# Attention scores of all heads at once as 32-row tiles in four banks, and pieces of the shared expert inside the routing

### What is the reference?

```python
x = x + L0_attn(layernorm(x), ...)      # 16 blocks of 128 tokens, D = 256, 16 heads of 16
x = x + L0_xattn(ctx, ctx, layernorm(x), ssm_kernel, D, 8)   # long convolution
x = x + L0_ffn(layernorm(x), ...)       # top-1 of 8 experts, plus one shared expert
x = x + L1_attn(layernorm(x), ...)
x = x + L1_xattn(layernorm(x), ctx, mask)
x = x + L1_ffn(layernorm(x), ...)
# attention, per block of 128 tokens and per head:
#   scores = q k^T / sqrt(16); probs = softmax(scores); out = probs v
# layer 0 then applies w_o; the shared expert is (silu(x wg) * (x wu)) wd
```

### What was edited?

All sixteen heads of a tile are scored at once: eight matmuls of 32 rows and 256 columns, one row group to each of four banks. A row group of 32 holds two heads in each half, so the keys are masked in pairs; the weight columns of Q and K are reordered on the host for it. Q, K and V of the next tile are made in the score banks 0, 1 and 2, each behind the subtraction that empties it, and the order of the work changes on all engines; the input of a tile is transposed one tile ahead, not two. In the expert stage, seven of the 16 pieces of the shared expert go into the routing loop, half a piece per tile, and the routing is unrolled on the scalar and vector engines.

```diff
 
-            S, T, O, M, X, QV, K = ps[0:2], ps[2], ps[3], ps[4], ps[5], ps[6], ps[7]
+            S, T, O, M, X = ps[0:4], ps[4], ps[5], ps[6], ps[7]
+            Q, K, V = S[0], S[1], S[2]
             OT = O
-            S2 = psum[:, 0:1024].rearrange("p (h k) -> p h k", k=P)
+            S2 = [psum[:, g * 1024:(g + 1) * 1024].rearrange("p (h k) -> p h k", k=P) for g in range(2)]
             prob2 = [work[:, g * 1024:(g + 1) * 1024] for g in range(2)]
...
-            def pe_scores(pe, t, u, g):
-
-                wait(pe, s["sub"], 2 * B + 2 * t + g)
-                for k in range(2):
-                    rows = slice(64 * k, 64 * k + 64)
-                    mm = pe.matmul(S[k], qT[u][rows, g, :], kTm[u][rows, g, :], start=True, stop=True)
+            def pe_scores(pe, t, u):
+
+                pe.wait_ge(s["q_sb"], 2 * B + 2 * (t + 1))
+                pe.wait_ge(s["k_sb"], 2 * B + 2 * (t + 1))
+                pe.wait_ge(s["v_sb"], B + t + 1)
+                wait(pe, s["sub"], 2 * B + 2 * t)
+                for c in range(KT):
+                    for i in range(GR):
+                        rows = slice(32 * i, 32 * i + 32)
+                        mm = pe.matmul(S[i][:, c * 2 * P:(c + 1) * 2 * P], qT[u][rows, c, :],
+                                       kTm[u][rows, c, :], start=True, stop=True, skip_group_check=True)
                 mm.then_inc(s["s_ps"], 1)
...
-                wait(pe, s["v_sb"], B + t)
+                wait(pe, s["sub"], 2 * B + 2 * t - 1)
...
-            def pe_v(pe, t, u):
...
+                wait(pe, s["sub"], 2 * B + 2 * t - 1)
...
+                wait(pe, s["sub"], 2 * B + 2 * t)
...
                 if there(t):
-                    pe.wait_ge(s["q_sb"], 2 * B + 2 * (t + 1))
-                    pe.wait_ge(s["k_sb"], 2 * B + 2 * (t + 1))
-                    pe_scores(pe, t, u, 0)
-                if there(t + 1):
-                    pe_q(pe, t + 1, 1 - u)
+                    pe_scores(pe, t, u)
                 if there(t - 1):
                     pe_turn(pe, t - 1, 1 - u, 2)
-                wait(pe, f.xnT, f.base_T + upto(t + 2))
                 if layer == 0:
-                    wait(pe, s["attT"], 2 * upto(t - 2))
-                follow("pe", pe, t, u, 0, X=X, KO=M)
-                if there(t + 1):
-                    pe_k(pe, t + 1, 1 - u)
+                    follow("pe", pe, t - 1, 1 - u, "X read")
+                    if there(t + 1):
+                        wait(pe, s["attT"], 2 * (t - 2))
+                        front_transpose(pe, f, t + 1, 1 - u, X)
+                    if there(t - 2):
+                        pe_att_turn(pe, t - 2)
+                else:
+                    wait(pe, f.xnT, f.base_T + upto(t + 1))
+                    follow("pe", pe, t, u, 0, X=X, KO=M)
                 if there(t - 1):
                     pe_turn(pe, t - 1, 1 - u, 3)
-                if layer == 0 and there(t - 2):
-                    follow("pe", pe, t, u, "X read")
-                    pe_att_turn(pe, t - 2, upto(t + 2))
-                follow("pe", pe, t, u, 1, X=X, KO=M)
-
-                if there(t):
-                    pe_scores(pe, t, u, 1)
-                if there(t - 1):
-                    pe_pv(pe, t - 1, 1 - u)
-                if there(t + 1):
-                    pe_v(pe, t + 1, 1 - u)
-                if there(t):
-                    pe_turn(pe, t, u, 0)
-                if there(t + 2):
-                    if layer == 0:
-                        wait(pe, s["attT"], 2 * (t - 1))
-                    follow("pe", pe, t, u, "X read")
-                    front_transpose(pe, f, t + 2, u, X)
                 if layer == 0 and there(t - 2):
                     if isinstance(t, int) and t == 2:
                         pe.wait_ge(w_o_loaded, 16)
                     pe_out(pe, t - 2)
-                if there(t):
-                    pe_turn(pe, t, u, 1)
+                if layer == 1:
+                    follow("pe", pe, t, u, 1, X=X, KO=M)
+                    if there(t + 1):
+                        follow("pe", pe, t, u, "X read")
+                        front_transpose(pe, f, t + 1, 1 - u, X)
+                if there(t - 1):
+                    pe_pv(pe, t - 1, 1 - u)
+                if there(t + 1):
+                    pe_q(pe, t + 1, 1 - u)
+                    pe_k(pe, t + 1, 1 - u)
+                if there(t):
+                    pe_turn(pe, t, u, 0)
                 if there(t - 1):
                     pe_o_turn(pe, t - 1)
+                if there(t + 1):
+                    pe_v(pe, t + 1, 1 - u)
+                if layer == 0:
+                    wait(pe, s["attT"], 2 * upto(t - 1))
+                    wait(pe, f.xnT, f.base_T + upto(t + 2))
+                    follow("pe", pe, t, u, 0, X=X, KO=M)
+                if there(t):
+                    pe_turn(pe, t, u, 1)
                 follow("pe", pe, t, u, 3, X=X, KO=M)
...
             def act_body(act, t, u, i):
 
+                if there(t - 1):
+                    act_copy(act, t - 1, 2)
+                if layer == 0:
+                    if there(t - 2):
+                        act.wait_ge(s["attT_ps"], t - 1)
+                    if there(t + 1):
+                        front_copy(act, f, t + 1, 1 - u, X, s["v_ps"], B + t)
+                    if there(t - 2):
+                        act_attT(act, t - 2)
+                else:
+                    follow("act", act, t, u, 1, X=X)
+                if there(t - 1):
+                    act_copy(act, t - 1, 3)
+                if layer == 1 and there(t + 1):
+                    front_copy(act, f, t + 1, 1 - u, X, s["v_ps"], B + t)
+                if there(t):
+                    act_exp(act, t, 0)
+                if there(t - 1):
+                    act_oT(act, t - 1)
                 if there(t + 1):
                     act_q(act, t + 1, 1 - u)
-                if there(t - 1):
-                    act_copy(act, t - 1, 2)
-                follow("act", act, t, u, 1, X=X)
-                if there(t - 1):
-                    act_copy(act, t - 1, 3)
-                if there(t):
-                    act_exp(act, t, 0)
-                if layer == 0 and there(t - 2):
-                    act_attT(act, t - 2)
+                if there(t):
+                    act_exp(act, t, 1)
+                    act_copy(act, t, 0)
                 if there(t + 1):
                     act_v(act, t + 1, 1 - u)
-                if there(t - 1):
-                    act_oT(act, t - 1)
-                if there(t):
-                    act_copy(act, t, 0)
-                if there(t + 2):
-                    front_copy(act, f, t + 2, u, X, s["v_ps"], B + t + 1)
-                if there(t):
-                    act_exp(act, t, 1)
+                if layer == 0:
+                    follow("act", act, t, u, 1, X=X)
+                if there(t):
                     act_copy(act, t, 1)
                 follow("act", act, t, u, 3, X=X)
...
+                dve.wait_ge(s["s_ps"], B + t + 1)
+                dve.tensor_reduce(m, S2[g], AX.X, ALU.max).then_inc(s["mx"], 1)
...
                         kTm[u][:, c, :].rearrange("p (e k) -> p e k", k=P),
-                        K[:, c * P:(c + 1) * P].unsqueeze(1).broadcast_to([P, GH, P]),
-                        bias[:, 2 + c:3 + c], of_head.unsqueeze(2).broadcast_to([P, GH, P]),
+                        K[:, c * P:(c + 1) * P].unsqueeze(1).broadcast_to([P, 2, P]),
+                        bias[:, 2 + c:3 + c], of_head.unsqueeze(2).broadcast_to([P, 2, P]),
...
                 follow("dve", dve, t, u, 0, KO=M)
                 if there(t):
                     dve_softmax(dve, t, 0)
-                if layer == 0 and there(t - 3):
-                    dve_x(dve, t - 3)
+                    dve_softmax(dve, t, 1)
                 if there(t + 2):
                     front_stats(dve, f, t + 2, u)
                 if there(t + 1):
                     dve_keys(dve, t + 1, 1 - u)
+                follow("dve", dve, t, u, 1, KO=M)
+                if layer == 0 and there(t - 2):
+                    dve_x(dve, t - 2)
+                if there(t - 1):
+                    dve_att(dve, t - 1)
+                follow("dve", dve, t, u, 2, KO=M)
                 if there(t + 2):
                     front_xn(dve, f, t + 2, u)
-                follow("dve", dve, t, u, 2, KO=M)
-                follow("dve", dve, t, u, 1, KO=M)
-                if there(t):
-                    dve_softmax(dve, t, 1)
                 follow("dve", dve, t, u, "2 end", KO=M)
-                if there(t - 1):
-                    dve_att(dve, t - 1)
                 follow("dve", dve, t, u, 3, KO=M)
...
 
 
             DOWN_FIRST = 8
+            def pe_half(pe, n, p, kt):
+                c, k = p // 2, p % 2
+                if kt == 0:
+                    pe.wait_ge([s["sh_silu"], s["sh_h"]][k], 2 * n + c + 1)
+                    if p == 0:
+                        pe.wait_ge(f.xnT, f.base_T + 4 * n + 4)
```

(126 more changed lines are left out.)

### What does the profiler show before the change?

One profiled execution on the slowest core, in us unless ns is written; L12 is line 12 of the kernel. 1 busy time (PEld: TensorE's weight loads), 2 busy tenths in 40 slices (PEclk: granted clock), 3 DMA queues, 4 the chain that ended last, 5 costly groups with the idle time before them and its releaser, 6 DMA issues. The chain is left out here.

```text
span 794.7 us, 15141 instructions
## 1 busy us (share of the span) xinstructions
PE 671.0 (84%) x4162; PEld 451.0 (57%) x4163; DVE 562.8 (71%) x1180; ACT 375.9 (47%) x828; POOL 329.1 (41%) x642
## 2 busy tenths in 40 slices
PE   5999999979999799988998878999998668916665
PEld 4677777744444485466776656766776423304444
DVE  5888888855999873234223888888888556459995
ACT  3566666650000021244231446556556446679993
POOL 2123222244767343401113552233332368658883
PEclk9999999998999857999999899999999879966667
DMA  8905000001232000264531130000000000000011
GB/s 306 386 2 181 1 0 0 1 1 24 51 45 52 14 0 34 86 201 134 147 108 59 54 106 2 1 1 0 0 0 2 0 2 0 0 0 2 0 53 53
DMA packets 27336, 41.92 MB, mean 53 GB/s; under 512 B 3520, under 2 KB 22608, under 8 KB 26400
## 3 DMA queue, kind: packets, MB, share of 16 engines
q1 hardware_dynamic: 23808, 31.14, 13.0%
q0 software_dynamic: 3488, 10.28, 3.6%
HBM read 31.15 MB, written 10.26 MB: 52 GB/s over the span
## 5 line engine op out<-in xcount | busy, mean ns | idle before, releaser
L216 POOL TENSOR_TENSOR var_eps<-mv,powers 128x1 f32<-128x1 f32 x96 | 19.1, 199 | 221.9 <-DVE mv L211 221.0
L301 PE MATMUL ps<-ident,work 128*128 128x128 f32 x512 | 78.7, 276 | 19.1 <-ACT wide L433 19.0
L654 PE MATMUL ps<-ctxT,small 128*128 128x512 f32 x192 | 85.0, 603 | 1.5 <-ACT xnT_all L630 0.8
L433 ACT COPY wide<-ps 128x512 f32<-128x512 f32 x128 | 75.5, 590 | 22.1 <-PE ps L301 22.0
L500 DVE TENSOR_REDUCE work<-ps 128x8 f32<-128x1024 f32 x64 | 78.0, 1218 | 6.7 <-PE ps L294 5.6
L503 DVE TENSOR_TENSOR work<-ps,work 128x1024 f32<-128x1024 f32 x64 | 78.4, 1225 | 5.3
L294 PE MATMUL ps<-wide,work 64*128 64x512 f32 x256 | 73.2, 648 | 8.5 <-DVE work L503 7.9
L301 PEld LDWEIGHTS ps<-ident,work 128*128 128x128 f32 x512 | 58.6, 141 | 34.7 <-issue 18.4
L428 ACT ACTIVATE work<-work 128x1024 f32<-128x1024 f32 x64 | 68.3, 1067 | 10.6 <-DVE work L503 10.3
L693 POOL TENSOR_TENSOR ctxT<-xn_all 128x1024 f32 (+1 forms) x32 | 59.9, 1893 | 25.8 <-PE ps L654 25.8
L654 PEld LDWEIGHTS ps<-ctxT,small 128*128 128x128 f32 x192 | 36.8, 193 | 47.4 <-issue 44.9
(11 more groups left out here) (191 smaller groups left out, 1531.3 us busy)
## 6 DMA issues: line engine op xcount, KB each, us to landing
wide<-in_expert_gu SPq DMA_DIRECT2D x1, 4096.0 KB, 21.0
small<-hank SPq DMA_DIRECT2D x32, 128.0 KB, 3.8
sorted_x<-small POOLq DMA_DIRECT2D x1, 2944.0 KB, 10.5
work<-sorted_x SPq DMA_DIRECT2D x23, 128.0 KB, 2.0
sorted_y<-work POOLq DMA_DIRECT2D x23, 128.0 KB, 2.4
xn_all<-in_ctx_rev_t SPq DMA_DIRECT2D x1, 2048.0 KB, 10.9
wide<-in_expert_d SPq DMA_DIRECT2D x1, 2048.0 KB, 25.2
xn_all<-in_ffn_w SPq DMA_DIRECT2D x2, 1024.0 KB, 6.2
```

Source lines behind the costliest of these rows:

```text
L301: mm = pe.transpose(T[:, h * P:(h + 1) * P], prob[r][:, h * P:(h + 1) * P], ident)
L433: act.copy(probT[r], T).then_inc(s["pT"], 1)
L654: mm = pe.matmul(ps[4 * u + o], toep[u][:, c, lt * P:(lt + 1) * P], kv[u][:, c, half * 512:(half + 1) * 512], start=(c == 1 - lt), stop=(c ...
```

### How long did it take before?

| | |
|---|---|
| median of 3 runs | 795.08 us (794.5 to 797.13) |
| profiled execution: time, span | 796.4 us, 794.7 us |
| busy PE / DVE / ACT / POOL | 671.0 / 562.8 / 375.9 / 329.1 us |
| mean granted clock of the tensor engine | 0.913 of full speed |

### Did it help?

The edit saved 2.6% of the run time.

The changed kernel takes 775.60 us (median of 4, 772.45 to 778.37) against 796.11 us of the kernel before, run beside it: a ratio of 0.9742, 95% interval 0.9698 to 0.9786, so 20.5 us faster. The prediction said 774 us. The profiled execution has a span of 770.6 us at a mean granted clock of 0.928.

What follows compares the result with a forecast made beforehand. The tensor engine was taken to set the pace in layer 0's attention, with neither engine full in layer 1. 795 - 13 (attention) - 8 (expert stage) = 774 us, 8 in 10 between 757 and 794 us.

Steps and rivals of the forecast that it cites:

- The row tiles run side by side: Attention scores: four row tiles of 32 rows with half the keys take about one burst of 1.13 us.
- The new waits: Attention: all sixteen heads scored before the first maximum, next Q, K, V behind 1.23 us subtractions; only 0.4 us credited per tile.
- the 1.05 us per tile: Attention scores: one burst instead of two of 1.13 us removes some 1.05 us of tensor work per tile.
- neither was full there: Layer 1's attention: tensor and vector engines busy 45.93 and 43.36 of 50.00 us.
- the 0.7 us that the prediction named: Attention's masked keys: 256 columns instead of 512 save the vector engine about 0.7 of 1.39 us per pair.
- until the scatter and its load bound the slots there is room for about 8 us: Expert stage: seven pieces moved into routing free 12.4 us behind it, about 8 us usable if the clock comes up.

### Why was the prediction right in the total and in the size of the attention's gain, and wrong in the expert stage?

**What made the kernel faster.** Mainly the new attention: it makes a tile's scores in one burst of 1.15 us on the tensor engine, with four row tiles side by side, instead of two bursts of 1.13 us, and the masked keys in 0.88 us on the vector engine instead of 1.39 us. The attention part alone gave a ratio of 0.9848, about 12 us (14.6 us by the medians, 796.79 to 782.17), and the seven pieces moved into the routing alone 0.9944, about 4.5 us; together the change gave 20.5 us (0.9742). That the tensor time of the scores counts is shown by issuing the scores twice in the changed kernel: 0.86 us more per tile on the tensor engine made a tile 0.87 us longer in layer 0 and 0.98 us longer in layer 1, and the kernel took 801.86 us, slower than before the change. The time of the masked keys counts too: made twice, they brought the kernel to 795.11 us. These two runs add work to the new order and cost 27 and 19 us, more together than the attention gained. No run tried the new scores, the smaller masking or the new order by itself, so how the gain divides among them is not shown.

**The row tiles run side by side.** The prediction took this from the pairs of 64 rows, and it held. Two instructions of one piece of the shared expert stream 512 columns in 0.87 us (15.70 us for 36); the scores of a tile are four times as many columns and would, by this estimate, take 3.5 us one after the other. The next work starts after 1.08 us, so 3.2 times faster. The Trainium skill, TensorEngine Tiling (Array Packing), section Theoretical Speedup, gives up to 4 times for a dimension of 32 or less, and its section Restrictions and Gotchas says that different row tiles can't use the same PSUM bank at the same time; the speedup agrees with this trace, and no run here tried two row tiles in one bank.

**The new waits cost most of it in layer 0, as foreseen.** The prediction credited 0.4 us of the 1.05 us per tile, 13 us in all, since all heads must be scored before the softmax and Q, K and V wait for the score banks. Measured: 12 us (9 to 16) with the attention alone. But the average hid two different layers: from the first tile's scores to the sixteenth's, layer 0 gained 3.7 us and layer 1 14.3 us. In layer 0, where the tensor engine had been busy without a gap, a tile went from 10.02 to 9.81 us only. The tensor engine now has gaps (37.67 of 40.00 us busy), for the most part behind two copies of the scalar engine, of a group of transposes and of the transposed attention output:

```profile
130.61 0.66 PE L307 MATMUL ps<-ident,work 128*128 128x128 f32 x4 [0.24 <-ACT wide L439]
131.49 1.13 PE L370 MATMUL ps<-w_o,work 128*128 128x256 f32 x4 [0.22 <-ACT work L463]
```

In the old order other tensor work filled them; this reading is from the traces, no run isolated it. In layer 1 a tile went from 10.79 to 10.09 us, and one tile brought 4.0 us by itself, which the prediction did not have. In layer 1's third tile the vector engine also does work that comes once, for the expert stages, some 4.6 us. In the old order the tensor engine stood idle for 3.59 us there, and its next scores took 2.08 us, not 1.13, at the lower of its two clock levels (mean granted clock of the tile 0.89). In the new order its longest wait is 1.65 us and the clock stayed at 1.00. So the agreement of 13 with 12 us is in part luck.

**Layer 1 was limited by both engines in one ring**, that is, in one chain of steps that leads from a tile's scores to the next tile's. The prediction saw that neither was full there (45.93 and 43.36 of 50.00 us) and drew no conclusion. Scores, the four softmax passes and the rest of the vector engine's tile now follow each other: making the masked keys twice, 0.78 us more on the vector engine, cost 0.88 us per tile in layer 1 and 0.16 us in layer 0, and 19 us in all, of which 3.5 us in the one tile with the extra work. So the shorter masking also earned its part in layer 1. I expected that run to cost at most 6 us, from the idle share of the vector engine: an idle share does not say that the engine is off the ring. The saving itself was 0.51 us per tile, not the 0.7 us that the prediction named, and its sum had no term for it: with half the columns the pair of operations went from 1.39 to 0.88 us, not to half.

**The failed step: "until the scatter and its load bound the slots there is room for about 8 us".** The prediction let the moved pieces bring the first slot of the routed experts forward until the scatter would hold it. The pieces left the stretch behind the routing (26.49 to 15.70 us: six of the seven came out of this row, one had run ahead of it), and the clock came up (0.50 until about 280 us, then 0.98). But the scatter and its load did not become the bound. The shared outputs still were: the first slot starts as the last of them is added. And they stretched from 9.9 to 16.4 us, because they now run while GpSimd issues the scatter: the vector engine stood still for 4.53 us and the tensor engine for 3.85 us, and the next matmuls took 2.05 us for four, twice the time of before. With only half of the tiles scattered, so that the scatter was issued when the outputs began, they took 8.5 us without a stall. That run halves the scatter and takes the overlap away at once, so it doesn't tell which of the two counts. Writing the vector engine's loop out changed nothing (776.84 us). So the term was 4.5 us and not 8. That the total of 774 us came so near to 775.6 us owes something to luck: the parts alone sum to about 17 us, and the runs of the changed kernel spread over 6 us.

**Left open.** What in the scatter holds the other engines is not shown; the profile calls the releaser remote, which means that it matched no instruction of this core with the signal. The program tells more: the addition that stood still waits for one semaphore only, and the matmuls of the shared outputs count it up. By the trace, whose ends of matmuls are modelled, they were over at 321.92 us (319.57 + 2.35), and the addition began at 325.20 us. So what came late is the end of these matmuls or their signal, not the vector engine's own work; why it came late stays open.

### What carries over to other kernels?

Price a cut by the ring it lies on: find the steps that lead from one tile's scores to the next tile's, and count what the cut takes from that ring and what new waits the new order adds. An engine that is busy 87% can still be on it, and the simplest test is to do the suspected work twice. When work is moved forward, look at what it, or what follows it, will now run beside.

### What did the runs show of the hardware that was not expected?

Engines stood still late in a run of sixteen indirect scatters by GpSimd. In the kernel before, the scalar engine waited for 7.45 us and the vector engine for 6.17 us, from after the eleventh scatter on, the scalar engine until 2.6 us behind the end of the last:

```profile
330.13 0.69 DVE L914 TENSOR_TENSOR work<-work,ps 128x512 f32 x1 [6.17 <-remote]
332.88 1.09 ACT L907 ACTIVATE work<-ps 128x512 f32<-128x512 f32 x2 [7.45 <-remote]
```

By the program both were waiting for a signal of the tensor engine's matmuls, and the tensor engine went on with the next pieces meanwhile (60 instructions in 26.49 us), so the waits cost little: later it stood still for 1.58 us for the vector engine. In the changed kernel the vector engine stood 4.53 us, with the loop written out 4.50 us, and with half a scatter not at all. The tensor engine's clock then fell as well: mean granted clock 0.79 in the changed kernel's window from 317.4 to 333.9 us, where it had been idle for 3.85 us, against 1.00 for the same outputs before.
